# Spreading maxima chunks and rope rounds over the steps of an attention unit, and turning the maxima in another PSUM bank

## The chip, the cores and the metric

The kernel runs on the 8 cores of one Trainium2 chip. Each core computes 2 of the 16 batch rows, with no exchange between cores. The metric is the device time in microseconds of the slowest core. In what follows TensorE multiplies matrices (PE in the rows, its weight loads PEld), VectorE is DVE, ScalarE is ACT, GpSimd is POOL, and SyncE (SP) issues the DMAs.

## The reference

For each batch row there are 256 tokens x of width 128 and a context of 1601 rows of width 128. The block computes

```python
x = x + tanh(g_xattn) * cross_attention(layernorm(x), ctx)   # 16 heads of 64, 4 key/value heads, rope on Q and K,
                                                             # a bias table by |i - j|, a mask, softmax, then Wo
x = x + tanh(g_ffn) * moe(layernorm(x))                      # 8 experts, hidden 512, gelu, the 2 best by gate
```

All is float32 in and out. The attention is softmax(Q K^T / 8 + bias) V with the maximum of each query's scores taken off first.

## The kernel before, in words

**Units and steps.** The attention of a core is cut into 8 units: one of 2 batch rows and one of 4 key/value heads, with its 4 query heads (1024 query columns). The keys of a unit are 13 tiles (KT) of 128, the last of 65. A unit therefore has 13 steps, t = 0 to 12. In step t TensorE computes the scores of key tile t + 1 (four matmuls, lines 767 and 772, two halves of 512 columns, each a high and a low product), and multiplies the exponentials of tile t - 1 with V into the bank op (`times_v`, line 790). ScalarE takes the exponentials out of PSUM (`exp`, line 563), GpSimd sums them for the denominator (`add`, lines 438 and 443). In step 12 TensorE does two products with V and the first scores of the next unit. VectorE adds the position bias to the scores of the first five tiles (NEAR; `bias_cols`, line 1074): tile 0 in two halves ahead of the unit, tiles 1 to 4 in steps 0 to 3.

**Maxima, one unit ahead.** The maxima of unit u + 1 are found during unit u from an approximate score product. It is cut into PA = 32 chunks: 8 blocks of 128 queries by 4 ranges of keys (CHUNKS; 320, 320, 481 and 480 keys). TensorE's `chunk` (line 743) writes chunk i to one of two PSUM banks, pa0 or pa1, by i % 2, and `take` waits until VectorE has read chunk i - 2 out of it. VectorE's `chunk` reads it: the first two ranges with the bias added, by a custom operation with a maximum (line 1049, followed by a short read of the accumulator), the other two by a plain reduce (line 1052). PA_STEPS says how many chunks fall into each step. In TensorE's program the first two chunks of a step stand between the score matmuls, the third ahead of the product with V, the fourth behind it. When all 32 are there, VectorE gathers them (`maxima`, line 1059), TensorE turns the 128 x 8 result (`turn_maxima`, line 749), VectorE writes it as one row (`maxima_out`, line 1066), and SyncE's DMA (line 309) puts it into row XROW of Q1, where the high products of the scores of the next unit use it.

**Keys and queries of the next pair of heads.** A pair q of key heads (two units) needs 7 key rounds (KC = 256 keys each, the last 65) and 4 query rounds. A round is six matmuls of TensorE (`prep_round`, lines 696 to 698) into the bank mp and three operations of VectorE (lines 1022, 1023, 1031) that apply the rope and add. PREP says in which step of which unit a round falls; the key rounds of pair q fall into unit 2q - 3, its query rounds into unit 2q - 2. Pair 1 is made in unit 0. TensorE does a round at the end of its step. VectorE does the same round one step later (`last_step`), behind the first two chunks and the bias addition, ahead of the third and fourth chunk. HIGHS and LOWS, made from PREP, say when ScalarE rounds the finished keys and queries to float16 (line 533 and 540) and when GpSimd takes the low part (line 450). V_STEPS places the value products of batch row 1, also in mp.

**Who uses mp.** The bank mp holds the rope rounds, the value products, the denominator (line 806, step 4), the turned maxima (step 10), and the output projection of the unit before (`out_proj`, line 817, step 11), whose result VectorE adds to X (`residual`, line 1096). TensorE takes mp only when the last user's reader is done: after a rope round this is VectorE's third operation of that round. Every engine works its own list in order, so an instruction that waits holds all behind it.

**Order on TensorE in a step** (from line 925): scores with chunks 1 and 2, first scores of the next unit in step 12, denominator (step 4), output projection (step 11), chunk 3, product with V, chunk 4, turning (step 10), rope round, value round.

**SyncE** issues in unit u in the order of its list: for even u below 6 mask rows, high keys, the bias window of unit u + 2, low keys, high queries, `max_row(u + 1)`, low queries; for odd u the bias window, then `max_row(u + 1)`.

After the units come the experts (lines 863 to 882), which the change doesn't touch.

Of the kernel before, what the change touches and what calls it, by code (L numbers as in the profile page):

```python
# [25 lines left out]
G = H // HKV  # L26
QT = M // 128
# [28 lines left out]
KROUNDS = (S2 + KC - 1) // KC  # L56
# [9 lines left out]
PA = G * QT * NCH  # L66


PA_STEPS = (2, 2, 2, 2, 4, 4, 4, 4, 4, 4, 0, 0, 0)
PA_FROM = [sum(PA_STEPS[:t]) for t in range(KT + 1)]  # L70
assert PA_FROM[-1] == PA

# [1 line left out]
AHEAD = 3  # L74
PREP = {(0, r - AHEAD + 1): (1, r) for r in range(AHEAD, ROUNDS)}
for _q in range(2, PAIRS):
    PREP.update({(2 * _q - 3, t): (_q, r) for r, t in enumerate((4, 5, 6, 7, 8, 9, 11))})
    PREP.update({(2 * _q - 2, 5 + r): (_q, KROUNDS + r) for r in range(G)})


_after = {qr: divmod(u * KT + t + 1, KT) for (u, t), qr in PREP.items()}
HIGHS = {_after[q, r]: (q, h) for q in range(1, PAIRS) for h, r in enumerate((KHALVES[0][2] - 1, KROUNDS - 1, ROUNDS - 1))}
LOWS = {divmod(u * KT + t + 1, KT): qh for (u, t), qh in HIGHS.items()}
V_AHEAD = 4
V_STEPS = {(2, 9): 0, (2, 10): 1, (2, 12): 2, (3, 0): 3, (3, 1): 4, (3, 2): 5, (3, 12): 6}
CTX_UNIT, FRONT_UNIT = 1, UNITS - 1
NORM_STEP = 6
OUT_STEP = (11,) * (UNITS - 1) + (8,)
# [19 lines left out]
def last_step(u, t):  # L108
    return divmod(u * KT + t - 1, KT)
# [7 lines left out]
def flamingo_block(nc, x, ctxT, mask, g_x, g_f, wq, wk, wv, wo2, bias_f, bias_far, gateT, w1, b1T, w2, b2,  # L117
                   rope_k, rope_q, ident_in, out):
    F32, F16 = mybir.dt.float32, mybir.dt.float16
    ALU = mybir.AluOpType  # L120
# [5 lines left out]
    with ctx:  # L126
# [6 lines left out]
        def sem(name):  # L133
            return ctx.enter_context(nc.semaphore(name))
# [17 lines left out]
        ident = sb("ident", [128, 128])  # L152
        ones = sb("ones", [128, 128])
        anyb = sb("anyb", [128, B])
# [4 lines left out]
        mred = sb("mred", [128, G * QT])  # L159
        mT = sb("mT", [G * QT, 128], F16)  # L160
# [61 lines left out]
        bank = {n: ps(n, 512) for n in ("pa0", "pa1", "op", "mp")}  # L222
        op, mp = bank["op"], bank["mp"]
# [16 lines left out]
        s = {n: sem(n) for n in names}  # L240
# [444 lines left out]
        def _(pe):  # L685
            frees = {}

            def take(bk, *read_out):

                if bk in frees:  # L690
                    pe.wait_ge(*frees[bk])
                frees[bk] = read_out
# [51 lines left out]
                          start=True, stop=True).then_inc(s["pa_ps"], 1)  # L744

            def turn_maxima(v):
                take("mp", s["mT_sb"], v + 1)
                pe.wait_ge(s["pm_red"], v + 1)
                pe.transpose(mp[0:G * QT, 0:128], mred[:, :], ident[:, :]).then_inc(s["mt_ps"], 1)

            def scores(u, t, hf, high):

# [170 lines left out]
            for u in range(UNITS):  # L923
                following = u + 1 < UNITS
                for t in range(KT):

                    chunks = list(range(PA_FROM[t], PA_FROM[t + 1])) if following else []
                    if t == KT - 1:
                        times_v(u, t - 1)
                    if t + 1 < KT:  # L930
                        for hf in range(2):
                            scores(u, t + 1, hf, 1)
                            if hf < len(chunks):
                                chunk(u + 1, chunks[hf])
                            scores(u, t + 1, hf, 0)
                    elif following:
                        first_scores(u + 1)
                    if t == 4 and u:
                        denominator(u - 1)
                    if t == OUT_STEP[u] and u:  # L940
                        out_proj(u - 1)
                    if (u, t) in PREP and at_once(u, t):
                        prep_round(*PREP[u, t], "mp")
                    early = 2 if (u, t) == (0, 4) else 3
                    for i in chunks[2:early]:
                        chunk(u + 1, i)

                    if KT * u + t and t < KT - 1:
                        times_v(*last_step(u, t))
                    for i in chunks[early:]:  # L950
                        chunk(u + 1, i)
                    if t == 10 and following:
                        turn_maxima(u + 1)
                    if (u, t) in PREP and not at_once(u, t):
                        prep_round(*PREP[u, t], "mp")
                    if (u, t) in V_STEPS:
                        values(1, V_STEPS[u, t], "mp")
                    if u == FRONT_UNIT and t == 4:
                        turn_tokens(0)
                    if u == FRONT_UNIT and t == 6:  # L960
                        gate_logits(0)
# [24 lines left out]
        def _(dve):  # L986
# [74 lines left out]
            def maxima_out(v):  # L1061
                b = v // HKV
                dve.wait_ge(s["mt_ps"], v + 1)
                if v:
                    dve.wait_ge(s["max_in"], 16 * v)
                dve.tensor_scalar(mT[:, :], mp[0:G * QT, 0:128], anyb[0:G * QT, b:b + 1], -1.0, ALU.mult, ALU.mult)\
                   .then_inc(s["mT_sb"], 1)

            def bias_cols(u, t, j0, nj):
# [7 lines left out]
            def bias(u, t):  # L1077
                dve.wait_ge(s["st_ps"], KT * u + t + 1)
                bias_cols(u, t, 0, G)
# [190 lines left out]
            for u in range(UNITS):  # L1270
                following = u + 1 < UNITS
                for t in range(KT):
                    if following:
                        for i in range(PA_FROM[t], min(PA_FROM[t] + 2, PA_FROM[t + 1])):
                            chunk(u + 1, i)
                    if t + 1 < NEAR:
                        bias(u, t + 1)
                    before = last_step(u, t)
                    if before in PREP and not at_once(*before):
                        prep_round(*PREP[before], "mp")  # L1280
                    if t == KT - 1 and following:
                        bias_first(u + 1, 0)
                        bias_first(u + 1, 1)
                    if (u, t) in PREP and at_once(u, t):
                        prep_round(*PREP[u, t], "mp")
                    if following:
                        for i in range(PA_FROM[t] + 2, PA_FROM[t + 1]):
                            chunk(u + 1, i)
                    if t == OUT_STEP[u] and u:
                        residual(u - 1)  # L1290
                    if t == 9 and following:
                        maxima(u + 1)
                    if t == 10 and following:
                        maxima_out(u + 1)
                    if u == FRONT_UNIT:
                        if t == 0:
                            dve.wait_ge(s["y_up"], HKV)
                            token_variance(0, QT, TT, 2)
                        if t == 2:
                            token_norm(0, QT, 2)  # L1300
                        if t == 4:
                            turned_low(0, M, 2)
                        if t == 7:
                            gate_start(0)
                        if t in DVE_SUMS[1:]:
                            last_sums(t)
                        if t in GATE_STEPS:
                            for part in GATE_STEPS[t]:
                                gate_weights(0, part)
# [82 lines left out]
```

## Time and profile before

| | us |
|---|---|
| median of 3 runs | 424.19 (422.19 to 473.33) |
| the profiled execution: time | 427.48 |
| the profiled execution: span of its slowest core (3) | 425.7 |
| spans of the 8 cores | 419.6 to 425.7 |
| PE busy | 387.7 (91%) |
| DVE busy | 277.1 (65%) |
| POOL busy | 279.0 (66%) |
| ACT busy | 192.2 (45%) |

The first scores of the units 0 to 7 are issued at 61.1, 100.0, 140.1, 179.8, 221.9, 259.5, 294.1 and 328.5 us of the span; the unit work is thus most of it. In the timeline rows a line gives the start, the duration from issue to the last result, the engine, line, operation and tiles, and how many in a row were merged. Matmuls overlap, so what one costs is the distance between two starts and not its duration. A bracket shows idle time of the engine before the instruction and what ended it.

### The profile page before, as it was taken

Reading aid. Unit: us, or ns where it says so; the run is one execution under the profiler, and the core shown is the slowest. Engines: PE = TensorE matmul, PEld = TensorE weight load, DVE = VectorE, ACT = ScalarE, POOL = GpSimd, SP = SyncE. Lnnn points to the kernel's source line nnn. Section 1 sums busy time; section 2 is a strip of 40 time slices with the busy share of each in tenths; the row PEclk is TensorE's granted clock in tenths of the full one; section 3 lists DMA queues with packets and bytes.
Section 4 is the critical chain, followed back from the end, with each engine's and each line's share of the span. In section 5 each row is a group of like instructions: output and inputs, shape, how many; then the busy total and the mean of one; then the engine's idle time right before and its main releaser. Section 6 shows DMA issues by size and latency. Waiting matters only on the chain.

```text
span 425.7 us, 5887 instructions; the slowest of 8 cores (419.6 to 425.7 us)
## 1 busy us (share of the span) xinstructions
PE 387.7 (91%) x2016; PEld 176.3 (41%) x2016; DVE 277.1 (65%) x701; ACT 192.2 (45%) x265; POOL 279.0 (66%) x142
## 2 busy tenths in 40 slices
PE   0755989999999999999999999999999979889997
PEld 0433343332334333443443333223223223479996
DVE  4772969886787868386869686774774807524322
ACT  4324104434724352454326343533644566597541
POOL 8284026988999798849787977997899886120000
PEclk9985559999999999999999999999999969999999
DMA  6899700344400360304003606403201010000000
GB/s 150 236 222 221 222 0 2 73 153 115 149 2 1 78 184 4 77 0 149 0 1 80 186 2 173 148 3 102 95 2 49 0 51 1 1 2 2 14 2 12
DMA packets 13685, 31.50 MB, mean 74 GB/s; under 512 B 2084, under 2 KB 3374, under 8 KB 13656
## 3 DMA queue, kind: packets, MB, share of 16 engines
q1 hardware_dynamic: 13656, 31.14, 26.7%
q8 instruction: 16, 0.26, 0.2%
q14 instruction: 13, 0.11, 0.1%
HBM read 22.72 MB, written 0.33 MB: 54 GB/s over the span
## 4 chain that ended last, share of the span: by engine, by line
PE 73%; DVE 12%; ACT 5%; DMA 4%; issue 3%; SPq 1%; POOL 1%; DVEq 0%; ACTq 0%
PE op L790 20%; PE pa L743 10%; PE st L767 10%; PE st L772 9%; PE pa L880 6%; PE mp L696 3%; DMA ident<-in_ident 2%; DVE st L1074 2%; DMA Q<-arena 2%; PE mp L806 2%; PE mp L697 2%; PE mp L698 2%; ACT E L563 2%; DVE junk L1049 2%; PE st L743 1%
## 5 line engine op out<-in xcount | busy, mean ns | idle before, releaser
L443 POOL TENSOR_TENSOR esum<-esum,E 128x1024 f32<-128x1024 f32 (+1 forms) x83 | 195.3, 2354 | 23.8 <-ACT E L563 16.6
L563 ACT ACTIVATE E<-st 128x1024 f32<-128x1024 f32 (+1 forms) x104 | 106.2, 1022 | 167.1 <-PE st L772 94.3
L790 PE MATMUL op<-E,V 128*64 128x512 f32 (+1 forms) x416 | 111.8, 621 | 0.0
L1052 DVE TENSOR_REDUCE pm<-pa 128x1 f32<-128x481 f32 x112 | 70.3, 652 | 17.8 <-PE pa L743 17.6
L767 PE MATMUL st<-Q,K 66*128 66x512 f16 (+1 forms) x208 | 78.5, 388 | 2.1 <-ACT E L563 2.1
L772 PE MATMUL st<-Q,K 128*128 128x512 f16 (+1 forms) x208 | 79.2, 387 | 0.0
L743 PE MATMUL pa<-K,Q 65*128 65x320 f16 x224 | 75.5, 338 | 0.6 <-issue 0.2
L1049 DVE CUSTOM_DVE_ANT_0 junk<-pa,WB 128x320 f32<-128x320 f32 x112 | 54.2, 489 | 17.6 <-PE pa L743 12.3
L1074 DVE SCALAR_TENSOR_TENSOR st<-WB,anyb,st 128x512 f32<-128x512 f32 (+1 forms) x48 | 48.0, 1016 | 15.2 <-PE st L767 14.3
L743 PEld LDWEIGHTS pa<-K,Q 65*128 65x128 f16 x224 | 21.7, 97 | 67.9 <-DVE pm L1049 37.3
L767 PEld LDWEIGHTS st<-Q,K 66*128 66x128 f16 (+1 forms) x208 | 21.0, 101 | 40.9 <-ACT E L563 24.6
L790 PEld LDWEIGHTS op<-E,V 128*64 128x64 f32 (+1 forms) x416 | 21.4, 136 | 32.5 <-issue 27.6
L426 POOL TENSOR_TENSOR arena<-arena 128x256 f32<-128x256 f32 (+1 forms) x14 | 9.9, 723 | 35.1 <-DVE arena L1017 35.1
L616 ACT ACTIVATE arena<-st,b_sb 128x256 f32<-128x256 f32 x64 | 25.0, 481 | 14.7 <-PE st L698 14.7
L438 POOL TENSOR_TENSOR esum<-E 128x1024 f32<-128x1024 f32 x8 | 18.9, 2362 | 18.5 <-ACT E L563 18.5
L880 PE MATMUL pa<-arena 128*128 128x128 f32 x256 | 30.9, 275 | 0.0
L772 PEld LDWEIGHTS st<-Q,K 128*128 128x128 f16 (+1 forms) x208 | 20.4, 101 | 24.8 <-issue 5.4
L880 PEld LDWEIGHTS pa<-arena 128*128 128x128 f32 x256 | 29.7, 192 | 0.2
L1216 DVE SCALAR_TENSOR_TENSOR X<-pa,wsel,X 128x128 f32<-128x128 f32 x32 | 9.7, 346 | 25.6 <-PE pa L880 25.6
L696 PE MATMUL mp<-arena 128*128 128x256 f16 (+2 forms) x56 | 15.5, 283 | 7.0 <-ACT V L545 4.1
L696 PE MATMUL st<-xnT,arena 128*128 128x256 f16 x64 | 17.5, 273 | 1.0 <-ACT arena L616 1.0
L450 POOL TENSOR_TENSOR arena<-arena 128x1024 f16<-128x1024 f32 (+1 forms) x8 | 13.8, 1728 | 5.8 <-ACT arena L533 5.8
(156 smaller groups left out, 465.3 us busy)
## 6 DMA issues: line engine op xcount, KB each, us to landing
WB<-bias_rel SPq DMA_DIRECT2D x8, 1536.0 KB, 7.9
K<-arena SPq DMA_DIRECT2D x24, 200.1 KB, 4.6
Q<-arena SPq DMA_DIRECT2D x24, 128.0 KB, 2.4
stage<-in_w SPq DMA_DIRECT2D x4, 512.0 KB, 3.7
arena<-in_w SPq DMA_DIRECT2D x4, 512.0 KB, 6.8
arena<-in_ctxT SPq DMA_DIRECT2D x2, 512.0 KB, 8.8
arena<-in_rope_k SPq DMA_DIRECT2D x2, 512.0 KB, 9.8
stage<-in_wq SPq DMA_DIRECT2D x2, 512.0 KB, 10.3
```

What stands on the lines that cost most here:

```text
L443: pool.tensor_tensor(acc[0:r], acc[0:r], E[0:r, n % ERING, :], ALU.add).then_inc(s["sum_up"], 1)
L563: act.activation(E[0:r, n % ERING, :], stp[n % 2][0:r, :], ACT.Exp).then_inc(s["e_up"], 1)
L616: act.activation(hid[n % HBUF][:, c * M:(c + 1) * M], stp[n % 2][:, c * M:(c + 1) * M], ACT.Gelu, bias=b1_sb[:, e * HC + c:e * HC + c + 1] ...
L696: pe.matmul(o, ah, bh, start=True, stop=False)
L743: pe.matmul(bank[bk][:, 0:n], Q1[0:MROW + 1, g, hq * 128:(hq + 1) * 128], K1[0:MROW + 1, g, k0:k0 + n], start=True, stop=True).then_inc(s[ ...
L767: last = pe.matmul(o, K1[0:XROW + 1, g, k], Q1[0:XROW + 1, g, cols], start=first, stop=not first)
L772: last = pe.matmul(o, K2[:, g, k], Q2[:, g, cols], start=first, stop=not first)
L790: last = pe.matmul(op[hf * D:hf * D + D, :], V[0:r, b, t, g * D:(g + 1) * D], E[0:r, n % ERING, hf * 512:hf * 512 + 512], start=(t == 0), ...
L880: last = pe.matmul(bank[bk][:, j * 128:(j + 1) * 128], hid[n % HBUF][:, t], W2[:, w], start=(c == 0), stop=(c == HC - 1))
L1049: dve.tensor_tensor_reduce(junk[:, i % 2, 0:n], src, WB[v % 2][:, j, a:a + n], 1.0, -3.0e38, ALU.add, ALU.max, pm[:, hq, c:c + 1]).then_in ...
L1052: dve.tensor_reduce(pm[:, hq, c:c + 1], src, AX.X, ALU.max).then_inc(s["pa_max"], 1)
L1074: dve.scalar_tensor_tensor(p3, WB[u % 2][:, j0:j0 + nj, t * 128:t * 128 + w], anyb[:, b:b + 1], p3, ALU.mult, ALU.add).then_inc(s["bias_do ...
```

## The change

The tuple PA_STEPS is changed: chunks also fall into step 10, step 3 gets four instead of two, and of the steps 4, 6, 8 and 9 each gets three instead of four. The key rounds of the pairs 2 and 3 go from the steps 4 to 9 and 11 to 4, 6 and 8 to 12, the query rounds from 5 to 8 to 4, 6, 7 and 8. The last value round of batch row 1 goes from step 12 to step 3 of unit 3. VectorE gathers the maxima in step 10 instead of 9. TensorE turns them in step 11, right behind the scores, instead of in step 10, and into the bank pa1 instead of mp (for unit 0 it stays mp). VectorE writes the row in step 11, ahead of the rope round, instead of at the end of step 10.

```diff
--- before.py
+++ after.py
@@ -66,7 +66,7 @@
 PA = G * QT * NCH
 
 
-PA_STEPS = (2, 2, 2, 2, 4, 4, 4, 4, 4, 4, 0, 0, 0)
+PA_STEPS = (2, 2, 2, 4, 3, 4, 3, 4, 3, 3, 2, 0, 0)
 PA_FROM = [sum(PA_STEPS[:t]) for t in range(KT + 1)]
 assert PA_FROM[-1] == PA
 
@@ -74,15 +74,15 @@
 AHEAD = 3
 PREP = {(0, r - AHEAD + 1): (1, r) for r in range(AHEAD, ROUNDS)}
 for _q in range(2, PAIRS):
-    PREP.update({(2 * _q - 3, t): (_q, r) for r, t in enumerate((4, 5, 6, 7, 8, 9, 11))})
-    PREP.update({(2 * _q - 2, 5 + r): (_q, KROUNDS + r) for r in range(G)})
+    PREP.update({(2 * _q - 3, t): (_q, r) for r, t in enumerate((4, 6, 8, 9, 10, 11, 12))})
+    PREP.update({(2 * _q - 2, t): (_q, KROUNDS + r) for r, t in enumerate((4, 6, 7, 8))})
 
 
 _after = {qr: divmod(u * KT + t + 1, KT) for (u, t), qr in PREP.items()}
 HIGHS = {_after[q, r]: (q, h) for q in range(1, PAIRS) for h, r in enumerate((KHALVES[0][2] - 1, KROUNDS - 1, ROUNDS - 1))}
 LOWS = {divmod(u * KT + t + 1, KT): qh for (u, t), qh in HIGHS.items()}
 V_AHEAD = 4
-V_STEPS = {(2, 9): 0, (2, 10): 1, (2, 12): 2, (3, 0): 3, (3, 1): 4, (3, 2): 5, (3, 12): 6}
+V_STEPS = {(2, 9): 0, (2, 10): 1, (2, 12): 2, (3, 0): 3, (3, 1): 4, (3, 2): 5, (3, 3): 6}
 CTX_UNIT, FRONT_UNIT = 1, UNITS - 1
 NORM_STEP = 6
 OUT_STEP = (11,) * (UNITS - 1) + (8,)
@@ -744,9 +744,10 @@
                           start=True, stop=True).then_inc(s["pa_ps"], 1)
 
             def turn_maxima(v):
-                take("mp", s["mT_sb"], v + 1)
+                bk = "pa1" if v else "mp"
+                take(bk, s["mT_sb"], v + 1)
                 pe.wait_ge(s["pm_red"], v + 1)
-                pe.transpose(mp[0:G * QT, 0:128], mred[:, :], ident[:, :]).then_inc(s["mt_ps"], 1)
+                pe.transpose(bank[bk][0:G * QT, 0:128], mred[:, :], ident[:, :]).then_inc(s["mt_ps"], 1)
 
             def scores(u, t, hf, high):
 
@@ -937,6 +938,8 @@
                         first_scores(u + 1)
                     if t == 4 and u:
                         denominator(u - 1)
+                    if t == 11 and following:
+                        turn_maxima(u + 1)
                     if t == OUT_STEP[u] and u:
                         out_proj(u - 1)
                     if (u, t) in PREP and at_once(u, t):
@@ -949,8 +952,6 @@
                         times_v(*last_step(u, t))
                     for i in chunks[early:]:
                         chunk(u + 1, i)
-                    if t == 10 and following:
-                        turn_maxima(u + 1)
                     if (u, t) in PREP and not at_once(u, t):
                         prep_round(*PREP[u, t], "mp")
                     if (u, t) in V_STEPS:
@@ -1063,7 +1064,7 @@
                 dve.wait_ge(s["mt_ps"], v + 1)
                 if v:
                     dve.wait_ge(s["max_in"], 16 * v)
-                dve.tensor_scalar(mT[:, :], mp[0:G * QT, 0:128], anyb[0:G * QT, b:b + 1], -1.0, ALU.mult, ALU.mult)\
+                dve.tensor_scalar(mT[:, :], bank["pa1" if v else "mp"][0:G * QT, 0:128], anyb[0:G * QT, b:b + 1], -1.0, ALU.mult, ALU.mult)\
                    .then_inc(s["mT_sb"], 1)
 
             def bias_cols(u, t, j0, nj):
@@ -1275,6 +1276,8 @@
                             chunk(u + 1, i)
                     if t + 1 < NEAR:
                         bias(u, t + 1)
+                    if t == 11 and following:
+                        maxima_out(u + 1)
                     before = last_step(u, t)
                     if before in PREP and not at_once(*before):
                         prep_round(*PREP[before], "mp")
@@ -1288,10 +1291,8 @@
                             chunk(u + 1, i)
                     if t == OUT_STEP[u] and u:
                         residual(u - 1)
-                    if t == 9 and following:
+                    if t == 10 and following:
                         maxima(u + 1)
-                    if t == 10 and following:
-                        maxima_out(u + 1)
                     if u == FRONT_UNIT:
                         if t == 0:
                             dve.wait_ge(s["y_up"], HKV)
```

## Rows read from the trace of the kernel before

**Rows 1.** The page: busy time and share of TensorE; its granted clock in 40 slices.
```profile
PE 387.7 (91%) x2016; PEld 176.3 (41%) x2016; DVE 277.1 (65%) x701; ACT 192.2 (45%) x265; POOL 279.0 (66%) x142
...
PEclk9985559999999999999999999999999969999999
```

**Rows 2.** Waits: who waited for whom, us in total, times, longest.
```profile
PEld pa L743 <- DVE pm L1049: 37.3, 65, 0.8
...
PEld mp L696 <- DVE arena L1031: 7.6, 22, 0.7
```

**Rows 3.** Timeline of TensorE in step 7 of unit 3, and its successor's first.
```profile
204.63 0.38 PE L767 MATMUL st<-Q,K 66*128 66x512 f16 x1
204.84 0.30 PE L743 MATMUL pa<-K,Q 65*128 65x320 f16 x1
...
205.92 0.38 PE L743 MATMUL pa<-K,Q 65*128 65x481 f16 x1
206.23 1.08 PE L790 MATMUL op<-E,V 128*64 128x512 f32 x4
...
207.63 0.28 PE L696 MATMUL mp<-arena 128*128 128x256 f16 x1
...
208.30 0.38 PE L767 MATMUL st<-Q,K 66*128 66x512 f16 x1
```

**Rows 4.** Timeline of VectorE in the same step.
```profile
205.36 0.49 DVE L1049 CUSTOM_DVE_ANT_0 junk<-pa,WB 128x320 f32<-128x320 f32 x1 [0.33 <-PE pa L743]
...
206.35 0.42 DVE L1022 TENSOR_TENSOR arena<-mp,arena 128x256 f32<-128x256 f32 x1
...
207.15 0.42 DVE L1031 TENSOR_TENSOR arena<-mp,arena 128x256 f32<-128x256 f32 x1
207.49 1.21 DVE L1052 TENSOR_REDUCE pm<-pa 128x1 f32<-128x481 f32 x2
```

**Rows 5.** Timeline, all engines, of a step in unit 5 with no round.
```profile
276.35 0.38 PE L743 MATMUL pa<-K,Q 65*128 65x480 f16 x1
...
276.77 0.66 DVE L1052 TENSOR_REDUCE pm<-pa 128x1 f32<-128x480 f32 x1 [0.54 <-PE pa L743]
...
277.48 0.31 PE L743 MATMUL pa<-K,Q 65*128 65x320 f16 x1
...
279.21 0.38 PE L743 MATMUL pa<-K,Q 65*128 65x480 f16 x1
```

**Rows 6.** Timeline of VectorE: the last bias addition of unit 5.
```profile
269.37 0.75 DVE L1074 SCALAR_TENSOR_TENSOR st<-WB,anyb,st 128x512 f32<-128x512 f32 x1
```

**Rows 7.** Timeline of TensorE in the steps 10 to 12 of unit 3.
```profile
215.64 0.38 PE L767 MATMUL st<-Q,K 66*128 66x512 f16 x1
...
217.61 0.27 PE L749 MATMUL mp<-ident,mred 128*8 128x128 f32 x1
217.72 0.38 PE L767 MATMUL st<-Q,K 66*65 66x512 f16 x1
...
218.60 1.05 PE L817 MATMUL mp<-wo_sb,oraw 128*128 128x128 f32 x8
...
221.89 0.60 PE L772 MATMUL st<-Q,K 128*128 128x512 f16 x2
222.33 0.60 PE L767 MATMUL st<-Q,K 66*128 66x512 f16 x2
```

**Rows 8.** Timeline of VectorE: the row of maxima of unit 4.
```profile
217.93 0.34 DVE L1066 TENSOR_SCALAR mT<-mp,anyb 8x128 f16<-8x128 f32 x1 [0.53 <-PE mp L749]
```

**Rows 9.** Timeline of TensorE: step 3 of unit 4, first scores of unit 5.
```profile
230.01 0.39 PE L767 MATMUL st<-Q,K 66*128 66x512 f16 x1
...
259.47 0.61 PE L772 MATMUL st<-Q,K 128*128 128x512 f16 x2
```

**Rows 10.** The page: DMA issues, KB each, median us from issue to landing.
```profile
Q<-arena SPq DMA_DIRECT2D x24, 128.0 KB, 2.4
```

**Rows 11.** Windows: stretch, its length, busy times, then granted clock, DMA share, GB/s.
```profile
342.70:349.60 6.90, 6.34 (x16) 1.90 (x18) 0.42 (x1) 4.04 (x9) 6.25 (x4) 0.51 0.23 76
```

## The prediction

> **What bounds the kernel now.** I read the page first: TensorE is busy for 387.7 us, 91% of the span [rows 1], so in the attention units it is the engine that sets the end. But its waits are short and regular. Most of them are waits of its weight loads for VectorE: for the reduction of a maxima chunk, and for the last operation of a rope round (7.6 us in 22 waits) [rows 2]. So I took one step apart on both engines, step 7 of unit 3, a pattern that nearly every step with four chunks and a round repeats [rows 3, 4]. A step has scores for the next key tile (0.87 us with no chunk between), chunks A and B placed between them, chunk C, the product with V, chunk D, then a rope round. Call 204.63 the start of the step.
>
> The reader should see a closed loop there. A is issued at +0.21 and VectorE takes it at +0.73 (0.52 later). VectorE reduces A and B, starts the rope round of the step before at +1.72, and TensorE's next round, which needs the same bank mp, starts 1.28 us later, at +3.00 [rows 3, 4]. The round takes 0.67, and the next step starts at +3.67. Chunks C and D lie inside the 3.00 us. TensorE would need about 1.99 (scores and V with their switch) + 0.68 (four chunks) + 0.67 = 3.33. The wait for mp costs the rest. So the length of such a step follows from the round on VectorE and not from the number of chunks. The prices I use below are these: a chunk of 320 keys 0.14 on TensorE, of 480 keys 0.20; a biased chunk occupies VectorE 0.58 (0.42 if another operation follows) and gives its bank back 0.55 after its start; a reduce occupies it 0.53 to 0.57, starts 0.42 after the issue and gives the bank back after 0.71 [rows 4, 5]; a round occupies it 1.14, and frees mp 1.28 after its start [rows 3, 4]. A step with four chunks and no round costs 2.86 [rows 5]: 2.67 and 0.17 of bank waits.
>
> **The change part by part.** No operation is added or removed: 32 chunks, 11 rounds and one turning per unit stay. What moves is their place. The important point is that VectorE does a round one step later than TensorE, after that step's first two chunks. Spreading rounds and chunks evenly by TensorE's steps puts VectorE's round of step 4 into step 5, and that of step 6 into step 7, which are the steps with four chunks and no round on TensorE.
>
> Units 1 and 3 (seven key rounds), steps counted from 0.
> - Step 3: two chunks more, 0.28, and 0.07 for C's wait on A's bank: +0.35. VectorE does the last bias addition between B and C (0.75 us, start to end [rows 6]), so C and D come late and step 4's A waits 0.13. Step 4 has one chunk less (0.14): +0.
> - Steps 5 and 6. In step 5 VectorE takes A at 0.73, B at 1.20, the round at 1.77 to 3.00 (the first round of a pair has a wait more, 0.1), C at 3.00, D at 3.58. The banks come back at 3.73 and 4.13. TensorE has no round in step 5 and is through at 2.74. Step 6's A wants 2.96 and gets 3.73, B goes at 4.30, C at 4.79 (0.07 late), V from 5.09 to 6.10, the round to 6.77.
> - Steps 7 and 8, in the same way with C a reduce from 2.86: A of step 8 waits 0.56, C 0.13. Together 6.63.
> - Step 9 (three chunks, round, after a round): the loop of mp. VectorE starts the round at 1.80, mp is free at 3.08, the step ends at 3.75.
> Steps 5 to 9 were 3.78 + 4 x 3.67 = 18.46 and become 6.77 + 6.63 + 3.75 = 17.15: -1.31.
> - Step 10 had nothing but the turning, 2.08 [rows 7]. Now two chunks and a round after a round: VectorE's round starts at 1.84, mp is free at 3.12, the end is 3.79: +1.71. The cheap end for it is TensorE's own 1.99 + 0.41 + 0.67 = 3.07.
> - Step 11 with the last product before the first scores of the next unit took 4.17 [rows 7]. Now TensorE turns the maxima after its scores, at 0.88. The row after the turning shows VectorE's operation 0.32 later (217.61 to 217.93) [rows 7, 8]. VectorE has put this operation ahead of the rope round of step 10, which holds mp, so the round starts at about 1.46 and mp is free at 2.74. The output projection, which writes mp, waited for nothing before (0.88 after the step's start, 217.72 to 218.60). It now starts at 2.74: 0.11 for the turning and a wait of 1.75, behind which all of TensorE stands. The work behind it is moved by 1.86, and a whole round of 0.67 stands where one of 65 keys took 0.19, so the step becomes 4.17 + 1.86 + 0.48 = 6.51: +2.34. If the wait is not there it is +0.6.
> - The 65-key round now stands after the first scores: +0.2. Sum for one unit: 0.35 - 1.31 + 1.71 + 2.34 + 0.2 = +3.3, two units +6.6.
>
> Unit 4, and unit 2 alike: step 3 +0.35; step 4 +0.65 (a round more, a chunk less, 0.13); steps 5 and 6 6.77 for 7.29; steps 7 and 8 stay at 3.67, they are the loop of mp; steps 9, 10 and 11 lose 0.23, gain 0.31 and gain 0.11. That is +0.7 on the 29.46 between its step 3 and the next unit [rows 9]. The 65-key round now falls into VectorE's step 0, where the bias additions leave it no idle time; about 0.5 us of lateness runs on to step 4: +0.5. I take +1.2 for unit 4 and +0.8 for unit 2, whose steps 9 and 10 already carry value rounds. Unit 0: its step 3 gets four chunks beside a round done at once and the last bias addition, so step 4's A waits 0.64; steps 5, 9 and 10 change by less than 0.4 each. I take +1.0, ends 0 and 1.5. Units 5 and 6 have no rounds: five steps with 0.17 of bank waits become three with 0.05 to 0.14, two with 0.17 to 0.29 and step 3 and 4 with 0.2: +0.1 each. Unit 7 and the rest are unchanged.
>
> The maxima's row must be in place for the second half of the first scores. Before, VectorE's operation at 217.93 stood 4.4 us ahead of that (scores with K1 from 222.33 [rows 7]). Now it ends about 1.55 into step 11, the scores want it at 4.3, so 2.75 are left; the nearest DMA row, 2.4 us from issue to landing [rows 10], just fits. I cost it at 0, upper end 0.5 in each of five units. On SyncE it stands behind the four query DMAs in units 2 and 4, which issue in step 10; they are out by then. The last value round of batch 1 moves from (3,12) to (3,3): 0.33 us of TensorE at either place. ScalarE's and GpSimd's roundings of the keys move one or two steps later, and the keys are wanted a unit later: 0.
>
> **Sum.** 2 x 3.3 + 1.2 + 0.8 + 1.0 + 0.2 = +9.8 us. The profiled execution has a span of 425.7 and a time of 427.48 and would become 437.3. The runs shown have a median of 424.19, so I forecast 424.2 + 9.8 = 434.0. A measurement of this kernel can tell about 2%, 8.5 us, from no change.
>
> **The rivals.**
> - *The spreading works* (the other side): with three chunks in a step VectorE keeps up and the waits for banks and mp go. Then steps cost TensorE's own time: in units 1 and 3 steps 5 to 9 cost 14.9 for 18.46, step 10 3.07, step 11 4.8, sum -1.7 each; units 2 and 4 -1.4 each; units 5 and 6 -0.9 each; unit 0 -1. About -9: 415. For it: the waits of rows 2. Against it: rows 3 and 4, where the loop of mp doesn't contain C and D. It decides at the round of step 9, which would start at +2.5 and not at +3.1. Chance 0.05.
> - *Step 11 doesn't wait* as I think, or the bank waits after the four-chunk steps are half as long, because VectorE's lateness is made up elsewhere: 9.8 - 3.5 = +6.3, 430, down to 427. Chance 0.22.
> - *The clock falls.* TensorE now stands 1.75 us in step 11 with 0.5 to 0.8 of waiting in each of the steps before. In unit 7, after a wait of 2.5 us, the granted clock was 0.51 in 342.7 to 349.6 [rows 11], the lower level, 1.2 GHz. Such a stretch costs half of its 6.9 us. In unit 1, in unit 3 or in both it gives 437 to 441. Chance 0.13. The Trainium skill (TensorE: Matmul & The Clock Gate, A second HAM failure mode: psum-queue depth-cycling) tells of a kernel that cycled through PSUM banks and whose many short TensorE waits made the clock swing. By that rule the change, whose waits get longer, would be on the bad side of it. The short waits of rows 3 and 5 did not do this: the page's slices stand at full clock there [rows 1].
> - *The maxima's row lands late*, 0.5 in five units: 436. Chance 0.05.
>
> **How the numbers follow.** The forecast has 0.55, with 430 to 438 as its own range (0.5 us either way per unit). The range is 427 to 440: it leaves out the rival of 415 and the tails. Slower by over 2% needs 432.7: most of the forecast's share (0.38) and the clock and row cases (0.17) with a little of the rest, 0.57. Faster 0.05. Within 2% 0.38.
>
> **What would show it.** In the changed profile's unit 3: steps 5 and 7 near 2.7 and steps 6 and 8 near 4.0; a chunk's weight load that waits 0.6 to 0.8 for VectorE at the start of steps 6 and 8; steps 9 and 10 at 3.7 to 3.8 each; the first matmul of the output projection 2.7 us after step 11's first scores. Units 5 and 6 stay within 0.3 us of 34.6 and 34.3. I am wrong if step 9's round starts at +2.5, or if the projection follows the turning at once.

## The result, and the profile after

The changed kernel takes 437.79 us (median of 5 runs), the kernel before 424.62 in the same measurement: a ratio of 1.0305, 95% interval 1.0251 to 1.036. It is slower by 3%, clear of what the measurement can tell. The ratio leaves out one run of each kernel in which some cores were in a slower state (481.96 and 473.33 us); the other four of the changed kernel took 435.28 to 439.37. The prediction was 434.0 with a range of 427 to 440.

The page of the changed kernel, beside [rows 1]: TensorE's share falls from 91 to 89%, its busy time hardly moves, and the clock has a dent in the tenth and eleventh slice that was not there before, and the dent before, in the 33rd slice, is gone.

```profile
span 436.0 us, 5887 instructions; the slowest of 8 cores (426.3 to 436.0 us)
...
PE 386.3 (89%) x2016; PEld 174.5 (40%) x2016; DVE 276.5 (63%) x701; ACT 193.1 (44%) x265; POOL 280.5 (64%) x142
...
PEclk9985579998899999999999999999999999999999
```

The waits of TensorE's weight loads, beside [rows 2]. The wait of a rope round's matmuls for VectorE's last operation was 7.6 us in 22 waits and is 13.6 in 14: fewer, longer.

```profile
PEld pa L743 <- DVE pm L1053: 31.1, 46, 1.0
...
PEld pa L743 <- DVE pm L1050: 22.2, 53, 1.3
PEld mp L696 <- DVE arena L1032: 13.6, 14, 1.5
```

**Steps 5 and 6 of unit 3**, TensorE and then VectorE, beside [rows 3, 4]. Step 5 runs from 205.74 to 208.50, 2.76 us, with four chunks and no round.

```profile
205.74 0.38 PE L768 MATMUL st<-Q,K 66*128 66x512 f16 x1
...
208.35 0.31 PE L743 MATMUL pa<-K,Q 65*128 65x320 f16 x1
208.50 0.38 PE L768 MATMUL st<-Q,K 66*128 66x512 f16 x1
209.45 0.31 PE L743 MATMUL pa<-K,Q 65*128 65x320 f16 x1 [0.57 <-DVE pm L1053]
```

```profile
207.51 0.42 DVE L1023 TENSOR_TENSOR arena<-mp,arena 128x256 f32<-128x256 f32 x1
...
208.41 0.42 DVE L1032 TENSOR_TENSOR arena<-mp,arena 128x256 f32<-128x256 f32 x1
208.75 0.65 DVE L1053 TENSOR_REDUCE pm<-pa 128x1 f32<-128x480 f32 x1
```

The reader should see the order on VectorE: the round of step 4 starts at 207.51, and only behind it, at 208.75, comes chunk C of step 5. Its bank is free 0.70 later, at 209.45, and TensorE's first chunk of step 6, which could have gone at 208.72, has stood for it.

**Steps 10 to 12 of unit 3**, TensorE and VectorE, beside [rows 7, 8].

```profile
226.68 0.38 PE L768 MATMUL st<-Q,K 66*65 66x512 f16 x1
...
227.55 0.27 PE L750 MATMUL pa<-ident,mred 128*8 128x128 f32 x1
229.38 1.16 PE L818 MATMUL mp<-wo_sb,oraw 128*128 128x128 f32 x8 [1.56 <-DVE arena L1032]
...
233.25 0.60 PE L773 MATMUL st<-Q,K 128*128 128x512 f16 x2
```

```profile
227.86 0.34 DVE L1067 TENSOR_SCALAR mT<-pa,anyb 8x128 f16<-8x128 f32 x1 [1.82 <-PE pa L750]
228.13 0.40 DVE L1023 TENSOR_TENSOR arena<-mp,arena 128x256 f32<-128x256 f32 x1
...
228.90 0.42 DVE L1032 TENSOR_TENSOR arena<-mp,arena 128x256 f32<-128x256 f32 x1
```

VectorE stands idle for 1.82 us, as its next instruction is the row and the row waits for the turning. The round of step 10, ready since the start of step 11, comes behind it, and the projection waits for the round until 229.38.

**The start of unit 1**, on core 0 (TensorE, then SyncE). This was not in the prediction.

```profile
97.63 0.81 PE L768 MATMUL st<-Q,K 66*128 66x512 f16 x3
99.44 0.30 PE L743 MATMUL pa<-K,Q 65*128 65x320 f16 x1 [1.00 <-issue]
```

```profile
95.79 0.69 SPq L309 DMA_DIRECT2D Q<-mT  x1
96.53 1.12 SPq L297 DMA_DIRECT2D Q<-arena  x2
```

The first chunk that is computed in unit 1 belongs to unit 2 and reads pair 1's queries. In unit 0 their DMAs stand on SyncE behind the maxima's row. The list of SyncE given ahead of the prediction puts the high queries ahead of the row for every even unit below 6; that is so in units 2 and 4, but in unit 0 the code issues high keys, bias window, row, high queries, low keys, low queries. The first chunk goes 1.0 us late; before, on the same core, it was 0.19. The bracket says issue, as the view finds no engine that released it: the landing of a DMA on this semaphore is what is left, and experiment 6 shows it.

In the table a step goes from its first score matmul to the next step's, and the numbers are medians over the 8 cores of one profiled execution. The cores agree within 0.03 us except at the start of unit 1.

| | before | after | predicted |
|---|---|---|---|
| unit 3, step 3 | 2.39 | 3.06 | 2.74 + 0.33 value round |
| step 4 | 4.45 | 4.31 | 4.45 |
| steps 5 + 6 | 7.45 | 6.79 | 6.77 |
| steps 7 + 8 | 7.34 | 6.64 | 6.63 |
| step 9 | 3.67 | 3.74 | 3.75 |
| step 10 | 2.08 | 3.78 | 3.79 |
| step 11 with the last product | 4.17 | 6.58 | 6.51 |
| unit 1, step 0 | 2.62 | 3.46 | no change |

The step durations predicted for unit 3 hold within 0.1 us but for step 4, which is 0.14 shorter than forecast. From the first scores of unit 0 to those of unit 7 the cores take 266.6 to 267.3 us before. After, six cores take 276.3 to 276.7 and two, 5 and 7, take 279.6. The two are the slowest cores by span. On them this stretch stands at the lower clock level, 1.2 GHz:

```profile
101.00:104.90 3.90, 2.82 (x14) 0.83 (x12) 2.76 (x7) 1.02 (x1) 3.11 (x2) 1.00 0.91 213
104.90:111.70 6.80, 6.80 (x18) 1.75 (x16) 3.87 (x6) 3.59 (x4) 3.71 (x2) 0.50 0.21 56
111.80:115.60 3.80, 3.80 (x17) 1.11 (x17) 3.79 (x7) 1.71 (x3) 3.80 (x3) 1.00 0.00 0
```

These are windows of core 5: stretch, length, busy time of PE, PEld, DVE, ACT, POOL, then granted clock, DMA share and GB/s. Ahead of the stretch TensorE was busy for 2.82 of 3.90 us; the rest is the wait for the query DMAs, 1.08 us on this core.

### The profile page after: what moved, and what is told of

Read it like the earlier page. It is cut to its first block, busy times and chain, and to the rows that moved or that the text cites. A ratio compares the mean times of both kernels' runs of the same rounds, so it can differ in the third digit from the quotient of the medians.

```text
span 436.0 us, 5887 instructions; the slowest of 8 cores (426.3 to 436.0 us)
## 1 busy us (share of the span) xinstructions
PE 386.3 (89%) x2016; PEld 174.5 (40%) x2016; DVE 276.5 (63%) x701; ACT 193.1 (44%) x265; POOL 280.5 (64%) x142
## 4 chain that ended last, share of the span: by engine, by line
PE 63%; DVE 16%; DMA 6%; issue 4%; ACT 4%; POOL 4%; SPq 1%; DVEq 0%; POOLq 0%; ACTq 0%
PE op L791 16%; PE pa L743 9%; PE st L768 8%; PE st L773 7%; PE pa L881 6%; DVE pm L1053 3%; DMA stage<-in_wq 3%; PE mp L696 3%; DVE junk L1050 3%; POOL esum L443 2%; PE mp L807 2%; PE mp L697 2%; PE mp L698 2%; DMA ident<-in_ident 2%; DVE arena L1032 2%
## 5 line engine op out<-in xcount | busy, mean ns | idle before, releaser
L743 PE MATMUL pa<-K,Q 65*128 65x320 f16 x224 | 76.4, 341 | 5.3 <-DVE pm L1053 3.0
L696 PE MATMUL st<-xnT,arena 128*128 128x256 f16 x64 | 17.5, 273 | 1.0 <-ACT arena L616 1.0
L698 PE MATMUL st<-xnT,arena 128*128 128x256 f16 x64 | 17.4, 273 | 0.0
```

The costliest lines, as they stand in the source:

```text
L696: pe.matmul(o, ah, bh, start=True, stop=False)
L698: return pe.matmul(o, ah, bl, start=False, stop=True)
L743: pe.matmul(bank[bk][:, 0:n], Q1[0:MROW + 1, g, hq * 128:(hq + 1) * 128], K1[0:MROW + 1, g, k0:k0 + n], start=True, stop=True).then_inc(s[ ...
```

## The experiments

In the experiments, "U0 to U7" means the time from the first scores of unit 0 to those of unit 7 on cores without a low-clock stretch in it, where there is one; it is 267 us before and 276.3 after.

**1. The queries ahead of the row.** The changed kernel, in unit 0's list on SyncE:

```diff
                     bias_window(u + 2)
-                    max_row(u + 1)
                     queries_high(q)
+                    max_row(u + 1)
```

> The changed kernel with one edit on SyncE: in unit 0 the DMAs of pair 1's high queries are issued ahead of the maxima's row. Theory A (the row now comes a microsecond later and holds back the query DMAs behind it): the 1.0 us wait of the first chunk of unit 1 (99.44 on core 0) goes, step 0 of unit 1 falls from 3.4 to 2.5 us on every core, and the low clock that two cores had at 103 to 112 us goes with it, so the slowest core loses 0.9 + 3.2 us: about 433.5, ratio to before 1.02. Rival (the wait is of the keys or of ScalarE, and the clock fell by itself): step 0 stays at 3.4 us and the ratio at 1.03.

Measured: 434.6 us, ratio 1.0229 (1.0181 to 1.0277). Step 0 of unit 1 is 2.51 us on the median core. But on four of the eight cores the wait is now another: the row lands late, and the high scores of unit 1 stand for it. On these four an issue on SyncE took longer: 1.56 and 1.69 us for the row on cores 4 and 1, 2.28 and 2.61 us for the second pair of query DMAs on cores 7 and 3. On the other four the row took 0.69 us and the pair 1.21 to 1.24, and nothing waited. Why those issues took longer is open. On core 4:

```profile
97.14 0.61 PE L773 MATMUL st<-Q,K 128*128 128x512 f16 x2
98.80 0.39 PE L768 MATMUL st<-Q,K 66*128 66x512 f16 x1 [1.06 <-DMA Q<-mT]
```

One core of these (3) fell to the low clock at 102 us. So the wait was that of the queries, and this order only hands it on.

**2. The round ahead of the row, on VectorE.** The changed kernel:

```diff
-                    if t == 11 and following:
-                        maxima_out(u + 1)
                     before = last_step(u, t)
                     if before in PREP and not at_once(*before):
                         prep_round(*PREP[before], "mp")
+                    if t == 11 and following:
+                        maxima_out(u + 1)
```

> The changed kernel with one edit on VectorE: in step 11 it does the rope round of step 10 first and writes the maxima's row after it. Theory A (mp is held by the round that stands behind the row's write): in units 1 and 3 the output projection starts 1.5 us after step 11's first scores instead of 2.8, step 11 falls from 6.58 to about 5.3 us, 1.2 us less in each of the two units, nothing in the others: ratio to before 1.025 from 1.0305. Rival (the projection waits for its input from GpSimd or for the turning itself): step 11 stays at 6.58.

Measured: 434.8 us, ratio 1.0233 (1.0176 to 1.0291). Step 11 of units 1 and 3 is 5.42 us for 6.58, 1.16 less in each, and no other step moves, on cores at the full clock; four cores were at the low clock after the start of unit 1. U0 to U7 is 274.1. In unit 3 of the profiled core, TensorE and VectorE, with step 11 from 226.85:

```profile
227.72 0.27 PE L750 MATMUL pa<-ident,mred 128*8 128x128 f32 x1
228.40 1.16 PE L818 MATMUL mp<-wo_sb,oraw 128*128 128x128 f32 x8 [0.40 <-DVE arena L1032]
```

```profile
227.92 0.42 DVE L1032 TENSOR_TENSOR arena<-mp,arena 128x256 f32<-128x256 f32 x1
228.26 0.33 DVE L1067 TENSOR_SCALAR mT<-pa,anyb 8x128 f16<-8x128 f32 x1
```

The projection starts 1.55 after the step's start and not 2.70. Of the wait 0.4 us stay, as the round of step 10 is itself only just handed over.

**3. The chunks alone.** The changed kernel with PREP and V_STEPS of before:

```diff
-    PREP.update({(2 * _q - 3, t): (_q, r) for r, t in enumerate((4, 6, 8, 9, 10, 11, 12))})
-    PREP.update({(2 * _q - 2, t): (_q, KROUNDS + r) for r, t in enumerate((4, 6, 7, 8))})
+    PREP.update({(2 * _q - 3, t): (_q, r) for r, t in enumerate((4, 5, 6, 7, 8, 9, 11))})
+    PREP.update({(2 * _q - 2, 5 + r): (_q, KROUNDS + r) for r in range(G)})
```

> The changed kernel with the rope and value rounds back in the steps of before: only the chunks are spread and the maxima turned in step 11. Theory A (length of a step with two rounds in a row is the loop of mp, not the chunks): in unit 3 steps 6 to 9 stay at 3.67 us with three or four chunks alike, step 10 is 2.4, step 11 4.3; units 1 and 3 are 0.8 us longer than before, units 2 and 4 0.5, unit 0 1.0, and the late row costs 0.9 in unit 1: +4 us, 428.5. Rival (the spreading of chunks pays where rounds stay): steps with three chunks and a round at 3.2 to 3.4 us, time at or under 424.

Measured: 430.61 us, ratio 1.0142 (1.0092 to 1.0192). Steps 6 to 9 of unit 3 are 3.71, 3.67, 3.67 and 3.74 us with three, four, three and three chunks: a chunk less saves nothing. U0 to U7 is 271.3, +4.2. Four cores were at the low clock between 99 and 109 us and lost up to 4.6 us there, which is likely why the time is higher than expected.

**4. The rounds alone.** The kernel before with PREP and V_STEPS of the change (the diff of experiment 3 read the other way).

> The kernel before with only the rope rounds and the last value round in their new steps; chunks and turning as before. Theory A (VectorE's round one step later falls into a four-chunk step without a round on TensorE, and the next step's first chunk waits for it): steps 5 and 7 of unit 3 at 2.8, steps 6 and 8 at 4.1 us, step 10 near 2.9, step 11 near 5.1; units 1 and 3 0.9 us longer than before, units 2 and 4 0.6: +3 us, 427.6. Rival (the rounds' new places alone make the loss): +8 us or more, 432.

Measured: 428.28 us, ratio 1.0086 (1.0062 to 1.011). Steps 5 and 7 of unit 3 are 2.83, steps 6 and 8 are 4.12 and 4.02, step 10 3.35 and step 11 5.42. U0 to U7 is 270.6, +3.6. I had put steps 10 and 11 at 2.9 and 5.1. In step 10 the round stands behind the turning in mp and waits until VectorE has read the turned maxima; in step 11 the projection waits for VectorE's round. On core 0:

```profile
213.87 0.27 PE L749 MATMUL mp<-ident,mred 128*8 128x128 f32 x1
214.58 0.28 PE L696 MATMUL mp<-arena 128*128 128x256 f16 x1 [0.43 <-DVE mT L1066]
...
216.79 1.16 PE L817 MATMUL mp<-wo_sb,oraw 128*128 128x128 f32 x8 [0.51 <-DVE arena L1031]
```

No core was at the low clock inside the units 0 to 6.

The parts give 4.2 + 3.6 = 7.8, the whole 9.3. Step 11 of units 1 and 3 has more than the rest: only the two together put the row ahead of a round, and the step gains 2.41 us where the parts gain 0.23 (experiment 3, 4.40) and 1.25 (experiment 4, 5.42). That is 0.9 in each of two units; in other steps the parts overlap and give 0.3 to 0.4 back.

**5. The turning alone.** The changed kernel with PA_STEPS, PREP and V_STEPS of before:

```diff
-PA_STEPS = (2, 2, 2, 4, 3, 4, 3, 4, 3, 3, 2, 0, 0)
+PA_STEPS = (2, 2, 2, 2, 4, 4, 4, 4, 4, 4, 0, 0, 0)
```

> The kernel before with only the turning moved (maxima gathered in step 10, turned in step 11 behind the scores into pa1, row written in step 11); chunks, rope and value rounds as before. Theory A: with no rope round in step 10 the output projection doesn't wait, so units 1 to 6 are as long as before within 0.1 us; only the row of unit 1 comes 1.0 us later, the query DMAs behind it too, and step 0 of unit 1 grows from 2.6 to 3.4 us on all cores, on some followed by the low clock and 3 us more: time 426 to 428.5, ratio 1.002 to 1.008. Rival (turning in step 11 costs in each unit): step 11 longer by 0.5 us or more in all units, +4 us.

Measured: 427.02 us, ratio 1.0031 (1.0000 to 1.0063). Steps 10 and 11 with no round in step 10 are together 6.27 us for 6.26, so a turning in step 11 costs nothing by itself. Step 0 of unit 1 is 3.49 and one core had the low clock behind it. I had not seen a gain: step 10 of unit 2 falls from 3.35 to 2.64, as the value round there no longer stands in mp behind the turning, where it waited for VectorE to read the maxima.

**6. The row between the queries.** The changed kernel. The first chunk needs the queries in Q1, the first high scores need the row, and Q2 is not needed for a unit:

```diff
                     sp.dma_start(Q1[0:D, e + i, :], qhp[i * D:(i + 1) * D, :]).then_inc(s["q1_in"], 16)
+                if q == 1:
+                    max_row(1)
                 for i in range(2):
                     sp.dma_start(Q2[D:2 * D, e + i, :], qhp[i * D:(i + 1) * D, :]).then_inc(s["q2_in"], 16)
...
                     bias_window(u + 2)
-                    max_row(u + 1)
                     queries_high(q)
```

> The changed kernel with SyncE's list in unit 0 in another order: the two high-query DMAs into Q1, then the maxima's row, then the two into Q2. Theory A (the first chunk needs only the DMAs into Q1, the first high scores only the row, and each was late behind the other in one of the two orders): both waits of unit 1's start go; first scores 0.88 us, step 0 2.5 us on every core, unit 1 42.8 us, no low clock between 100 and 112 us on any core; about 433, ratio 1.02. Rival (the low clock there doesn't follow from the wait): some cores still at the low clock in that stretch.

Measured: 433.21 us, ratio 1.0192 (1.0157 to 1.0227). On every core the first scores take 0.9, step 0 2.5 and unit 1 42.8 us, 0.9 less than after, and no core is at the low clock between 66 and 340 us. SyncE of the profiled core:

```profile
93.18 1.11 SPq L297 DMA_DIRECT2D Q<-arena  x2
95.64 0.69 SPq L311 DMA_DIRECT2D Q<-mT  x1
96.37 1.11 SPq L301 DMA_DIRECT2D Q<-arena  x2
```

**7. Three chunks where VectorE has a round.** The changed kernel:

```diff
-PA_STEPS = (2, 2, 2, 4, 3, 4, 3, 4, 3, 3, 2, 0, 0)
+PA_STEPS = (2, 2, 2, 3, 4, 3, 4, 3, 4, 3, 2, 0, 0)
```

> The changed kernel with the chunk counts of steps 3 to 9 exchanged: three chunks in steps 3, 5, 7 and 9 (where VectorE does a round and TensorE in units 1 and 3 mostly none), four in steps 4, 6 and 8. Theory A (the waits of 0.6 to 0.8 us come from a four-chunk step in which VectorE has a round): in unit 3 the first chunks of steps 6 and 8 don't wait, steps 5 to 8 together 12.0 us instead of 13.4, in units 2 and 4 steps 5 and 6 together 6.1 instead of 6.8; 4 to 5 us less than the changed kernel, ratio 1.02. Rival (the banks pa0 and pa1 are simply too few for any uneven spread): the sum of steps 5 to 8 unchanged within 0.3 us.

Measured: 432.6 us, ratio 1.0175 (1.0139 to 1.021). In unit 3 steps 5 to 8 are 2.61, 3.70, 2.61 and 3.64: 12.56 for 13.43. The long wait at the start of step 6 is gone; a shorter one, for the bank of its second chunk, is left (0.29 us where no wait would be: it could have gone at 203.39):

```profile
202.59 0.39 PE L768 MATMUL st<-Q,K 66*128 66x512 f16 x1
202.81 0.30 PE L743 MATMUL pa<-K,Q 65*128 65x320 f16 x1
...
203.68 0.31 PE L743 MATMUL pa<-K,Q 65*128 65x320 f16 x1
```

So of the 1.4 us expected per unit 0.9 came. Units 2 and 4 have 0.5 less. U0 to U7 is 273.6, 2.7 less than after, where 4 to 5 were expected.

**8. The round ahead of the chunks.** The kernel before. This goes at the loop that held its steps at 3.67 us:

```diff
@@ VectorE, at the top of a step
+                    before = last_step(u, t)
+                    rounds = before in PREP and not at_once(*before)
+                    if rounds:
+                        prep_round(*PREP[before], "mp")
                     if following:
                         for i in range(PA_FROM[t], min(PA_FROM[t] + 2, PA_FROM[t + 1])):
                             chunk(u + 1, i)
@@ VectorE, further down
-                    before = last_step(u, t)
-                    if before in PREP and not at_once(*before):
-                        prep_round(*PREP[before], "mp")
@@ TensorE
-                    early = 2 if (u, t) == (0, 4) else 3
+                    early = 2 if (u, t) in PREP else 3
```

> The kernel before with two edits of order: VectorE does the rope round of the last step ahead of the step's chunks and not behind the first two, and in a step with a round TensorE issues the third chunk behind the product with V, with the fourth. Theory A (the loop of mp, from chunk A over VectorE's two reductions and the round to TensorE's next round, sets the 3.67 us): the round on TensorE no longer waits, the step is bound by both engines' work at 3.36 to 3.5 us, and the 19 such steps save 0.2 to 0.3 us each: 4 to 5 us, about 420.5, ratio 0.99. Rival (VectorE's work and the two banks hold the step at 3.67 anyway): chunk D or A of the next step waits instead, ratio 1.00 or more.

Measured: 419.88 us, ratio 0.9893 (0.9856 to 0.993). In unit 3 the steps with four chunks and a round are 3.33 or 3.43 us from step 6 on (step 5 is 3.54), and U0 to U7 is 262.5, 4.5 less than before. Step 7 of unit 3, TensorE, then VectorE, beside [rows 3, 4]:

```profile
198.78 0.38 PE L767 MATMUL st<-Q,K 66*128 66x512 f16 x1
...
200.02 1.08 PE L790 MATMUL op<-E,V 128*64 128x512 f32 x4
201.03 0.68 PE L743 MATMUL pa<-K,Q 65*128 65x481 f16 x2
201.55 0.27 PE L696 MATMUL mp<-arena 128*128 128x256 f16 x1
...
202.21 0.38 PE L767 MATMUL st<-Q,K 66*128 66x512 f16 x1
```

```profile
199.25 0.41 DVE L1022 TENSOR_TENSOR arena<-mp,arena 128x256 f32<-128x256 f32 x1
...
200.04 0.42 DVE L1031 TENSOR_TENSOR arena<-mp,arena 128x256 f32<-128x256 f32 x1
200.38 0.48 DVE L1049 CUSTOM_DVE_ANT_0 junk<-pa,WB 128x320 f32<-128x320 f32 x1
```

VectorE is through with the round at 200.46, a full 1.1 us before TensorE wants mp at 201.55. The loop is open. The steps after the last round of a unit paid for it, though: step 9 of units 0 and 4 is 3.58 (2.83 before), of unit 2 4.24 (3.67), because the third chunk still stood ahead of the product there and waited for a first chunk that now came behind the round.

**9. The round ahead, and the good part of the change.** The kernel before with experiment 8, the turning of experiment 5, the order of experiment 6, and

```diff
-                    early = 2 if (u, t) in PREP else 3
+                    early = 2 if (u, t) in PREP or (last_step(u, t) in PREP and not at_once(*last_step(u, t))) else 3
```

> The kernel before with the rope round ahead of the chunks on VectorE, the third chunk behind the product with V in the steps with a round and in the step after one (the latter is new), the turning in step 11 in pa1, and the row of unit 1 between the DMAs into Q1 and into Q2. Theory A: step 9 of units 0, 2 and 4, which grew to 3.58 and 4.24 us when only the round was moved ahead, comes back to 3.0 and 3.6; step 10 of unit 2 loses the 0.7 us that the turning in mp cost beside a value round; unit 1 starts without a wait: 2.5 us less than with the round ahead alone, about 417.5, ratio 0.983. Rival (the gains don't add, as another wait takes their place): 420, ratio 0.989 as with the round ahead alone.

Measured: 418.92 us, ratio 0.9841 (0.9797 to 0.9885). Step 9 of units 0 and 4 is 2.68, of unit 2 3.33, step 10 of unit 2 2.64, and unit 1 starts without a wait on six cores; on the other two its high scores start 0.2 and 0.3 us late. U0 to U7 is 259.3 us. This version beats both kernels.

**10. The change with the round ahead.** The changed kernel with the three edits of order of experiment 9.

> The changed kernel with the same three edits (round ahead of the chunks on VectorE, third chunk behind the product in the steps of a round and after one, row of unit 1 between the DMAs); in step 11 the round now also stands ahead of the row. Theory A (most of the change's loss is waits for mp and for the banks of chunks behind a round): in unit 3 step 9 falls from 3.74 to 3.2, step 10 from 3.78 to 3.1, step 11 from 6.58 to 5.4, steps 5 to 8 from 13.4 to about 12.6 us: 9 to 10 us less than the changed kernel with the row in order, about 423.5, ratio 0.996. Rival (spreading as such costs, whatever the order): ratio 1.01 or more.

Measured: 422.44 us, ratio 0.9919 (0.9896 to 0.9942). In unit 3 step 9 is 3.12, step 10 3.06, step 11 5.42 and steps 5 to 8 12.72. U0 to U7 is 263.8: 12.5 us less than the changed kernel's and still 4.5 more than experiment 9, which keeps the old places. Half of the 4.5 is step 11 in units 1 and 3, 5.42 us for 4.30. So with the old order the new places cost 9.3 us and with the new order 4.5: about half of the loss came through the order, and the rest is the places themselves, so the rival isn't wholly wrong.

## Why the prediction was right

The direction, the mechanism and the size of almost every step in unit 3 came out as worked out: the loop of mp holds the steps with three chunks too (experiment 3; step 9 at 3.74), and opening it shortens them (experiment 8), VectorE's round one step later makes the next step's first chunk wait (experiments 4 and 7), and the row ahead of the round costs over a microsecond in step 11 (experiment 2). By units the forecast had +1.0, 3.3, 0.8, 3.3, 1.2, 0.1 and 0.1 for units 0 to 6, 9.8 in all with 0.2 of it in units 5 and 6. Measured, from first scores to first scores on cores with the full clock: 0.9, 3.6, 0.6, 3.3, 1.0, 0 and 0, some 9.4. The forecast counted in other borders: in this cut unit 3 has taken a value round of 0.33 us from unit 4, and its last key round, 0.18, lies in unit 4. In the forecast's borders the two are at 3.2 and 1.1. Unit 1's 3.6 holds two things that I did not have: +0.85 in step 0, and a 0.36 us hitch in step 8 before (4.03 against 3.67 in unit 3) that is gone in the changed kernel (3.81 in both units).

**The step that missed** is the one on SyncE. I looked at max_row in units 2 and 4, where it stands behind the query DMAs, and costed it at nothing; the rival I made of it was a late row in five units. The list I had written down for SyncE was wrong for unit 0: there the row stands ahead of the queries of pair 1, and the turning one step later holds these back. On core 0 the row was issued 2.27 us ahead of unit 1's first scores before (94.70 to 96.97) and 1.40 ahead after (95.79 to 97.19). The row itself was never late in the changed kernel. By itself this cost 0.85 us. And on two of eight cores TensorE fell to the low clock behind it and lost 3.3 us more, and these two were the slowest. Experiment 6, without this wait, gives the size over several runs: a ratio of 1.0192 for 1.0305, 4.8 us. On the scale of 424.62 that is 432.8 without it and 437.6 with it, so the forecast of 434.0 fits the kernel without this wait within its interval (431.3 to 434.3), and the rest of the measured time was not in the sum. That 437.8 still lies in the range owes something to luck, as no term of the sum and no rival stood for this wait. The pair of profiled executions alone does not show this size, as the slowest core before stood at the low clock too, in unit 7 [rows 11], and no core of the changed kernel did.

**The rivals.** "The spreading works" is refuted: its deciding point, the round of step 9 of unit 3, starts 3.07 after the step's start, as forecast, and not at 2.5 (TensorE, on core 5):

```profile
219.16 0.38 PE L768 MATMUL st<-Q,K 66*128 66x512 f16 x1
...
222.23 0.28 PE L696 MATMUL mp<-arena 128*128 128x256 f16 x1 [0.41 <-DVE arena L1032]
```

"Step 11 doesn't wait" is refuted by the wait of 1.56 us ahead of the projection, and the bank wait at the start of step 6, 0.57 us of idle time, is as long as worked out. "The row lands late" did not come about in the changed kernel. "The clock falls" came about, but not where I put it. The wait of 1.56 us in step 11 of units 1 and 3 did not bring it on any core of a profiled execution. A lower clock followed the wait of 1.0 us at the start of unit 1 on some cores: on 12 of the 40 cores of the five profiled kernels that have it (the change and experiments 2, 3, 5 and 7), and on none of the 48 cores of the six that don't (before and experiments 4, 6, 8, 9 and 10). In experiment 1, where it is a wait for the row, it was one core of 8. Experiment 6, which takes only this wait out, has it on none, so the wait is the likely cause, by eight cores of one profile and by the count over all; it is not shown beyond that. Why one core falls and its neighbour does not is open. Ten of the 96 cores also stood at the low clock for 3.4 us near the start of unit 0, with and without the wait at unit 1, and of the 13 that fell at unit 1 four were among these ten. The Trainium skill (TensorE: Matmul & The Clock Gate, A second HAM failure mode: psum-queue depth-cycling) tells of a kernel whose frequent short TensorE waits between groups of matmuls made the clock swing. Here TensorE's waits of 0.3 to 0.7 us in the steps 6 to 10 did not: the clock stood at full there on every core.

## What to carry to other kernels

When work is spread evenly over the steps of one engine, check where the second engine does its share: here it lags a step, so an even list for TensorE was an uneven one for VectorE. Find the loop that sets a step (a bank handed to and fro) before moving load: taking chunks out of a step saved nothing while the loop of mp stood, and two edits of order that opened it gave 1.1% (experiment 8). And follow a delayed instruction into every queue behind it, in each unit by itself: a row of 2 KB, one microsecond late in the one unit where it stood ahead of other DMAs, cost 0.85 us by its delay and, with the low clock that followed on some cores, some 4.8 us of the measured time.

## What was not expected of the hardware

A TensorE wait of about 1.0 us at the start of unit 1 was followed on 12 of 40 cores by a stretch at the lower clock, 6.8 us long on cores 5 and 7 of the changed kernel, while the waits of 1.56 us in step 11 of units 1 and 3 were followed by none. The wait of 2.55 us in unit 7, the same in both kernels, was followed by the lower clock on 5 of 8 cores before and on none after. So the length of a wait alone did not decide it here. Issuing took SyncE 0.69 us for the row of 2 KB and 1.12 us for two query DMAs of 128 KB each. In experiment 1 one such issue took 1.56 to 2.61 us on four cores, and on just these the row was late.
